# A Mamba block with a mixture of experts: one of four scalings with B on GpSimd, a third buffer of scaled input, new places for the jobs

## The edit

The last of the four token blocks of xb is scaled on GpSimd, two units ahead, the other three on ScalarE, one unit ahead as before. xb has three buffers in place of two, prod five in place of six, c_wide three in place of four. The transposes of the second half of dt*u (states' second pass over the channels) move to steps 1 and 10 of the next chunk. All jobs have new steps and banks, and several results are taken up one or two steps later.

```diff
--- before.py
+++ after.py
@@ -31,39 +31,42 @@
...
 TURN_LAG = (7, 7, 6, 6) + (5,) * 28
...
-PROD_SLOTS = 6
+PROD_SLOTS = 5
+XB_SLOTS, C_SLOTS = 3, 3
+XB_POOL = (3,)
+XB_ACT = (0, 1, 2)
...
 Q_XNT = ((0,), (1,))
-Q_YG = ((2,), (4,), (10,), (11,))
-Q_GT = (10,)
-Q_XC = ((5, 6), (8, 9), (13, 14), (17, 18))
-Q_Z = ((15, 16), (19, 20), (21, 22), (23, 24))
-Q_LOGIT = (25, 26)
-Q_LOGIT_TURN = (35,)
-Q_OUT = ((29, 30), (37, 38), (43, 44), (47, 48))
+Q_YG = ((3,), (6,), (12,), (15,))
+Q_GT = (21,)
+Q_XC = ((5, 6), (14, 15), (16, 17), (21, 22))
+Q_Z = ((7, 8), (10, 11), (19, 20), (24, 25))
+Q_LOGIT = (17, 18)
+Q_LOGIT_TURN = (30,)
+Q_OUT = ((27, 28), (36, 37), (38, 39), (43, 44))
 Q_XD = (31, 32, 33, 34)
-Q_BC = (39,)
-Q_DT = ((40,), (44,), (48,), (52,))
-Q_DUT = ((55,), (57,), (61,), (62,))
-Q_MOE = ((3, 4), (4, 5), (6, 7), (12, 13), (18, 19), (26, 27), (35, 36), (40, 41),
-         (45, 46), (49, 50), (51, 52), (53, 54), (55, 56), (58, 59), (59, 60), (61, 62))
...
-Q_ACC = (38, 6)
-Q_GATE_Y = (3, 5, 12, 13)
...
-Q_SILU = 27
...
-Q_E2 = 52
...
-Q_NORM = 52
...
+Q_BC = (38,)
+Q_DT = ((39,), (41,), (47,), (53,))
+Q_DUT = ((53,), (56,))
+Q_DUT_LATE = ((1,), (10,))
+Q_MOE = ((2, 3), (4, 5), (12, 13), (23, 24), (29, 30), (41, 42), (46, 47), (48, 49), (49, 50), (50, 51), (54, 55), (56, 57), (58, 59), (59, 60), (60, 61), (61, 62))
...
+Q_ACC = (39, 7)
+Q_GATE_Y = (4, 7, 13, 16)
...
+Q_SILU = 29
...
+Q_E2 = 48
...
+Q_NORM = 32
...
@@ -209,11 +212,11 @@
         hist = sb("hist", [P, 3, DT, HIST])
         edge = sb("edge", [P, 3, DT, HIST])
         state = sb("state", [P, 3, NSTATE, DT])
-        xb = sb("xb", [P, 2, TB, HD])
+        xb = sb("xb", [P, XB_SLOTS, TB, HD])
         dA = sb("dA", [P, DT, CT])
         h = sb("h", [P, H_SLOTS, HK, CT])
         yT = sb("yT", [P, TB, HD])
-        c_wide = sb("c_wide", [P, 4, CT])
+        c_wide = sb("c_wide", [P, C_SLOTS, CT])
         prod = sb("prod", [P, PROD_SLOTS, CT])
         c_rows = nc.dram_tensor("c_rows", (RATIO, NSTATE, CT), F32).ap()
@@ -431,12 +436,15 @@
         def unit_before(slots, i):
 
             at = i - 1
-            while slots[at % STEPS] != slots[i]:
+            while slots[at % len(slots)] != slots[i]:
                 at -= 1
             return at
 
         PROD_SLOT = [i % PROD_SLOTS for i in range(STEPS)]
         X_SLOT = [q % X_BANKS for q in range(STEPS)]
+        XB_SLOT = [m % XB_SLOTS for m in range(UNITS)]
+        C_SLOT = [m % C_SLOTS for m in range(UNITS)]
+        C_LOADS = [16 * C_SLOT.count(slot) for slot in range(C_SLOTS)]
 
         def slot_before(ck):
@@ -535,9 +543,9 @@
                 if m == 0:
                     sp.wait_ge(c_stored, ck.count(16, 16))
                     apart(sp, passed)
-                wait(sp, prod_ready, ck.count(STEPS, HK * (m - 3)))
+                wait(sp, prod_ready, ck.count(STEPS, HK * (unit_before(C_SLOT, m) + 1)))
                 apart(sp, passed)
-                sp.dma_start(c_wide[:, m % 4, :], c_rows[ck.part, n:n + 1, :].to_broadcast((P, CT))).then_inc(c_loaded[m % 4], 16)
+                sp.dma_start(c_wide[:, C_SLOT[m], :], c_rows[ck.part, n:n + 1, :].to_broadcast((P, CT))).then_inc(c_loaded[C_SLOT[m]], 16)
 
             def steps(ck, has_back=True, has_front=True, has_norm=True, has_steps=True):
                 f, b, g = ck.step(1), ck.step(-1), ck.step(2)
@@ -668,10 +676,24 @@
                 m, kk = i // HK, i % HK
                 pool.wait_ge(scan_done, ck.count(STEPS, i + 1))
                 if kk == 0:
-                    pool.wait_ge(c_loaded[m % 4], ck.count(4 * UNITS, 16 * (m // 4 + 1)))
+                    pool.wait_ge(c_loaded[C_SLOT[m]], ck.count(C_LOADS[C_SLOT[m]], 16 * (m // C_SLOTS + 1)))
                 wait(pool, prod_turned, ck.count(STEPS, unit_before(PROD_SLOT, i) + 1))
-                pool.tensor_tensor(prod[:, PROD_SLOT[i], :], h[:, m % H_SLOTS, kk, :], c_wide[:, m % 4, :],
+                pool.tensor_tensor(prod[:, PROD_SLOT[i], :], h[:, m % H_SLOTS, kk, :], c_wide[:, C_SLOT[m], :],
                                    ALU.mult).then_inc(prod_ready, 1)
+
+            def scale_b(ck, m, t):
+
+                half, n = m // NSTATE, m % NSTATE
+                if n == 0 and half == 0:
+                    pool.wait_ge(duT_ready, ck.count(2, t // 2 + 1))
+                    pool.wait_ge(bc_ready, ck.count(1, 1))
+                if n == 0 and half == 1:
+                    pool.wait_ge(duL_ready, ck.count(2, t // 2 + 1))
+
+                wait(pool, x_filled, ck.count(STEPS, HK * (unit_before(XB_SLOT, m) + 1)))
+                apart(pool, passed)
+                pool.tensor_scalar(xb[:, XB_SLOT[m], t, :], duT[:, t, half * HD:(half + 1) * HD], bc[:, ck.part, t, n:n + 1],
+                                   1.0, ALU.mult, ALU.mult).then_inc(xb_pool, 1)
 
             def save_state(ck, pair):
@@ -689,6 +711,10 @@
                         multiply_c(ck, q)
                         if q % 4 == 3:
                             save_state(ck, q // 4)
+                    m = q // HK + 2
+                    if q % HK == 0 and (has_steps if m < UNITS else has_front):
+                        for t in XB_POOL:
+                            scale_b(ck if m < UNITS else f, m % UNITS, t)
                     if has_back:
                         for k in range(DT):
                             if q == Q_GATE_Y[k]:
@@ -758,43 +784,55 @@
                 if q == Q_E2:
                     act.wait_ge(gate_chain, f.count(N_GATE, len(Q_TOP2)))
                     act.activation(gs[:, 4, :], gs[:, 3, :], ACT.Exp).then_inc(e2_ready, 1)
-                if q == Q_XD[-1] + 2:
+                if q == Q_XD[-1] + 3:
                     bank = take(f, (XDBL, 0))
                     wait(act, c_stored, f.count(16))
                     act.copy(bcT, bank[XR:XW, :]).then_inc(xd_ready, 1)
                     act.copy(xdR[0:XR, :], bank[0:XR, :]).then_inc(xdH_ready, 1)
-                if q == Q_BC[0] + 2:
+                if q == Q_BC[0] + 3:
                     bank = take(f, (BC, 0))
                     act.copy(bc[:, f.part, :, :], bank[:, 0:TB * NSTATE].rearrange("p (t x) -> p t x", t=TB)).then_inc(bc_ready, 1)
                 for k in range(DT):
-                    if q == Q_DT[k][-1] + 2:
+                    if q == Q_DT[k][-1] + 3:
                         bank = take(f, (DELTA, k))
                         if k == 0:
 
                             wait(act, dA_ready, f.count(STEPS, -STEPS))
                         act.activation(dt[:, f.part, k, :], bank[:], ACT.Exp, bias=b_dt[:, k:k + 1]).then_inc(v_ready, 1)
-                    if q == Q_DT[k][-1] + 5:
+                    if q == Q_DT[k][-1] + 7:
                         act.wait_ge(vmin_ready, f.count(DT, k + 1))
                         act.activation(dt[:, f.part, k, :], dt[:, f.part, k, :], ACT.Ln, bias=1.0).then_inc(ln_ready, 1)
-                for j in range(TB):
-                    if q == min(Q_DUT[j][-1] + 2, STEPS - 1):
-                        half, t = j // 2, 2 * (j % 2)
+                for j in range(2):
+                    if q == Q_DUT[j][-1] + 3:
                         bank = take(f, (DUT, j))
 
-                        wait(act, xb_ready, f.count(TB * UNITS, (half - 1) * TB * NSTATE))
-                        act.copy(duT[:, t:t + 2, half * HD:(half + 1) * HD], bank[:].rearrange("p (t d) -> p t d", t=2)).then_inc(duT_ready, 1)
+                        wait(act, xb_act, f.count(len(XB_ACT) * UNITS, -len(XB_ACT) * NSTATE))
+                        wait(act, xb_pool, f.count(len(XB_POOL) * UNITS, -len(XB_POOL) * NSTATE))
+                        act.copy(duT[:, 2 * j:2 * j + 2, 0:HD], bank[:].rearrange("p (t d) -> p t d", t=2)).then_inc(duT_ready, 1)
+
+            def take_late(ck, q):
+                for j in range(2):
+                    if q == Q_DUT_LATE[j][-1] + 3:
+                        act.wait_ge(side_filled, side_count(ck, (DUT_LATE, j)))
+
+                        wait(act, xb_act, ck.count(len(XB_ACT) * UNITS))
+                        wait(act, xb_pool, ck.count(len(XB_POOL) * UNITS))
+                        act.copy(duT[:, 2 * j:2 * j + 2, HD:2 * HD],
+                                 bank_of((DUT_LATE, j))[:].rearrange("p (t d) -> p t d", t=2)).then_inc(duL_ready, 1)
 
             def scale_b(ck, m, t):
 
                 half, n = m // NSTATE, m % NSTATE
-                if n == 0:
-                    act.wait_ge(duT_ready, ck.count(TB, 2 * half + t // 2 + 1))
+                if n == 0 and half == 0:
+                    act.wait_ge(duT_ready, ck.count(2, t // 2 + 1))
                     act.wait_ge(bc_ready, ck.count(1, 1))
-                if t == 0:
-
-                    wait(act, x_filled, ck.count(STEPS, HK * (m - 1)))
-                act.activation(xb[:, m % 2, t, :], duT[:, t, half * HD:(half + 1) * HD], ACT.Identity,
-                               scale=bc[:, ck.part, t, n:n + 1]).then_inc(xb_ready, 1)
+                if n == 0 and half == 1:
```

(123 more changed lines are left out.)

## The computation

```python
xn = _layernorm(x)
h = xn @ fc1_w.T + fc1_b
xc, z = jnp.split(h @ in_proj_w.T, 2, axis=-1)
u = silu(causal 4-tap convolution of xc, weights conv_w, + conv_b)
dt_low, Bm, Cm = jnp.split(u @ x_proj_w.T, [16, 32], axis=-1)
dt = softplus(dt_low @ dt_proj_w.T + dt_proj_b)
def step(hstate, t):
    dA = exp(dt_t[..., None] * A)
    hstate = dA * hstate + (dt_t * u_t)[..., None] * B_t[:, None, :]
    y_t = einsum('bdn,bn->bd', hstate, C_t)
y = (ys + u * D) * silu(z)
mamba = (y @ out_proj_w.T) @ fc2_w.T + fc2_b
x = x + mamba + moe(xn)
```

## Where the time went without the edit

| | value |
|---|---|
| time, median of 3 | 4411.32 us (4405.44 to 4411.32) |
| the profiled execution's own time | 4408.36 us |
| its span | 4406.4 us |
| TensorE busy | 3850.2 us (87%) |
| ScalarE busy | 3714.6 us (84%) |
| VectorE busy | 3629.3 us (82%) |
| GpSimd busy | 3215.3 us (73%) |
| scan, VectorE, 2048 | 2586.7 us, 1272 ns each |
| prod, GpSimd, 2048 | 2616.4 us, 1285 ns each |
| xb, ScalarE, 4096 | 1843.6 us, 499 ns each |
| dA, ScalarE, 2048 | 1461.8 us, 714 ns each |
| xb's transposes, TensorE, 8192 | 1300.3 us |

### Profiler output for the unedited kernel

One profiled execution on the slowest core, in us unless ns is written; L12 is line 12 of the kernel. 1 busy time (PEld: TensorE's weight loads), 2 busy tenths in 40 slices (PEclk: granted clock), 3 DMA queues, 4 the chain that ended last, 5 costly groups with the idle time before them and its releaser, 6 DMA issues.

```text
span 4406.4 us, 90889 instructions
## 1 busy us (share of the span) xinstructions
PE 3850.2 (87%) x24616; PEld 3199.7 (73%) x24616; DVE 3629.3 (82%) x4936; ACT 3714.6 (84%) x7321; POOL 3215.3 (73%) x3418
## 2 busy tenths in 40 slices
PE   4888988888888889888888889898888898888988
PEld 2677777777777777777777777777777777777777
DVE  2888978888888888887888788897888888888986
ACT  2988888888888888888988889888888888888886
POOL 1777877777777777776777677787777777777876
PEclk7999999999999999999999999999999999999999
DMA  2222222222222222222222222222222222222222
GB/s 65 73 73 79 79 77 72 74 76 79 76 75 76 71 79 77 79 73 69 80 79 76 71 79 76 76 79 78 70 77 74 79 76 73 78 73 77 74 75 63
DMA packets 210658, 331.00 MB, mean 75 GB/s; under 512 B 25449, under 2 KB 78194, under 8 KB 210082
## 3 DMA queue, kind: packets, MB, share of 16 engines
q1 hardware_dynamic: 210082, 324.37, 23.7%
HBM read 306.46 MB, written 17.83 MB: 74 GB/s over the span
## 4 chain that ended last, share of the span: by engine, by line
PE 49%; issue 17%; ACT 16%; DVE 12%; POOL 4%; DVEq 1%; ACTq 0%; SPq 0%; POOLq 0%; DMA 0%
PE ps_j L1073 22%; PE ps_x L1184 14%; PE ps_a L1195 10%; ACT xb L796 6%; DVE h L1015 6%; ACT dA L819 3%; POOL prod L673 2%; DVE u L941 2%; ACT sz L832 1%; DVE acc L1003 1%; ACT L728 1%; ACT L757 1%; PE ps_j L1140 1%; POOL wide L658 1%; ACT sz L828 1%
## 5 line engine op out<-in xcount | busy, mean ns | idle before, releaser
L673 POOL TENSOR_TENSOR prod<-h,c_wide 128x512 f32<-128x512 f32 x2048 | 2616.4, 1285 | 925.3 <-DVE h L1015 865.6
L1015 DVE TENSOR_TENSOR_SCAN h<-dA,state,ps_x 128x512 f32<-128x512 f32 x2048 | 2586.7, 1272 | 642.7 <-PE ps_x L1184 329.3
L796 ACT ACTIVATE xb<-duT,bc 128x256 f32<-128x256 f32 x4096 | 1843.6, 499 | 262.1 <-PE ps_x L1184 259.7
L1184 PE MATMUL ps_x<-ident,xb 128*128 128x128 f32 x8192 | 1300.3, 283 | 396.0 <-ACT xb L796 303.5
L1184 PEld LDWEIGHTS ps_x<-ident,xb 128*128 128x128 f32 x8192 | 1014.1, 145 | 802.8 <-issue 425.0
L819 ACT ACTIVATE dA<-dt,A 128x512 f32<-128x512 f32 x2048 | 1461.8, 714 | 22.7 <-DVE h L1015 21.5
L1195 PE MATMUL ps_a<-ident,prod 128*128 128x128 f32 x8192 | 1253.0, 280 | 0.7 <-POOL prod L673 0.5
L1073 PE MATMUL ps_j<-w_exp,xnT 128*128 128x512 f32 x3072 | 974.2, 428 | 64.4 <-DVE acc L1003 40.4
L1195 PEld LDWEIGHTS ps_a<-ident,prod 128*128 128x128 f32 x8192 | 994.7, 145 | 1.2 <-POOL prod L673 0.7
L1073 PEld LDWEIGHTS ps_j<-w_exp,xnT 128*128 128x128 f32 x3072 | 538.3, 196 | 158.6 <-DVE acc L1003 48.0
L1003 DVE SCALAR_TENSOR_TENSOR acc<-ps_j,gates,acc 128x256 f32<-128x256 f32 x1024 | 472.7, 467 | 32.0 <-PE ps_j L1073 29.3
(11 more groups left out here) (123 smaller groups left out, 2336.0 us busy)
## 6 DMA issues: line engine op xcount, KB each, us to landing
c_wide<-c_rows SPq DMA_DIRECT2D x1024, 256.0 KB, 3.1
xin<-in_L_attn_x_dram SPq DMA_DIRECT2D x32, 512.0 KB, 4.5
acc<-in_L_attn_x_dram SPq DMA_DIRECT2D x32, 512.0 KB, 3.8
out_dram<-acc SPq DMA_DIRECT2D x128, 128.0 KB, 1.7
h<-in_L_attn_in_proj_w_dram SPq DMA_DIRECT2D x1, 1024.0 KB
dt<-in_L_ffn_We_dram SPq DMA_DIRECT2D x1, 1024.0 KB
u<-in_L_ffn_We_dram SPq DMA_DIRECT2D x1, 1024.0 KB
c_rows<-small SPq DMA_DIRECT2D x32, 32.0 KB, 2.4
```

The lines of the kernel that those rows point to most:

```text
L673: pool.tensor_tensor(prod[:, PROD_SLOT[i], :], h[:, m % H_SLOTS, kk, :], c_wide[:, m % 4, :], ALU.mult).then_inc(prod_ready, 1)
L796: act.activation(xb[:, m % 2, t, :], duT[:, t, half * HD:(half + 1) * HD], ACT.Identity, scale=bc[:, ck.part, t, n:n + 1]).then_inc(xb_rea ...
L1015: dve.tensor_tensor_scan(h[:, m % H_SLOTS, kk, :], dA[:, q % DT, :], ps_x[X_SLOT[q]][:], state[:, slot_before(ck), n, k:k + 1], ALU.mult, ...
L1184: last = pe.transpose(ps_x[X_SLOT[q]][:, t * P:(t + 1) * P], xb[:, m % 2, t, kk * P:(kk + 1) * P], ident[:])
```

## On the chip

Change in run time: -8.7%.

The changed kernel takes 4025.08 us (median of 4, 4024.96 to 4031.79) against 4409.63 us: 385 us less, a ratio of 0.9133 with a 95% interval of 0.9117 to 0.9149. The profiled execution took 4031.79 us, its span is 4030.0 us.

What follows compares the result with a forecast made beforehand. The prediction took the ring of waits around the scan as the bound, no engine being full. Recovering 9 us a chunk less 3 for GpSimd, net 6 times 32, written as 195, took 4411 to about 4215 us, range 4060 to 4390.

Steps and rivals of the forecast that it cites:

- the ring of waits around the scan: Claimed bound of the kernel, no engine being full: the scan loses 329 us to transposes of xb, 268 us to dA.
- The step that failed in size: Per chunk, 9 of the 17 us VectorE loses around the silu and the Ln recovered, less 3 for GpSimd: net 6.
- three stretches: In one chunk, VectorE works 8.89 of 15 us at the silu, 6.90 of 14 behind it, 9.09 of 13 at the Ln.
- The step that failed in cause: Moving 1024 of 4096 scalings off ScalarE, 499 ns each, saves it 16 us a chunk; later Ln and third buffer help.
- no lead at the silu: First hole in the chunk: ScalarE is full, 14.70 of 15 us, while VectorE works only 8.89.
- the third xb buffer lets ScalarE run ahead: At ScalarE's scaling of xb, an extra buffer was said to let it run ahead; no separate size given.
- the Ln at the end of the softplus, taken two steps later: ScalarE's Ln, waiting 258 us in all for GpSimd's clamp, moves from five steps after its matmul to seven.
- The hole behind the silu: Stretch just after the silu: granted clock 0.67, VectorE works 6.90 of 14 us; no separate price for the clock.
- GpSimd's price: GpSimd's 32 scalings at 559 ns add 18 us to about 100 a chunk; most fits its idle time.
- the 3 us a chunk to give back: Deduction per chunk for GpSimd's added scaling and one prod buffer less, with the transposes' lag unchanged.

## Looking back

### Why the prediction was wrong in size and cause

The forecast was 4215 us with a range from 4060 to 4390; the time was 4025 us, below the range. Faster was right; the gain was 385 us where 195 were forecast, and the cause given for it was not the main one. **The main cause is the new places of most jobs, with the steps at which their results are taken up: without them the same split and buffers took 4462 us, 1.0% more than before. The third xb buffer is worth 73 us and the split 38 us, and both need those places.**

- That the ring of waits around the scan bounds the kernel, and no engine's sum, was right: the scans' own time stayed at 2587 us, and their idle time fell by 410 us.
- The step that failed in size: VectorE was said to lose 17 us a chunk in three stretches (at the silu, behind it, and around step 50); 9 were counted as recovered, less 3 for GpSimd, which makes 6 net (times 32 that is 192 us, written as 195). The scan's idle time at steps 27 to 36 and 50 fell from 15.9 to 1.6 us, so 14 came back and not 9. Elsewhere 2.9 us opened and 1.9 closed. The net was 13 us of idle time a chunk, and 12 us of the time.
- The step that failed in cause: the gain was put down to 16 us a chunk less work on ScalarE, with the third buffer and the later Ln. With all four token blocks scaled on ScalarE again, and everything else as changed, the kernel took 4063 us: nine tenths of the gain stay. The prediction read the change as a shift of load, and the new steps, most of the diff, had no term in its sum. The split alone, put into the old places with its buffers, would have been a loss, so that the direction came out right owes little to the reason given.
- That ScalarE has no lead at the silu was right, and it is what the change mends. ScalarE finishes the dA of that step 1.9 us ahead of its scan in the kernel before and 5.2 us after, and the scan's idle time there fell from 5.4 to 1.2 us a chunk, by an estimate from these two numbers 134 us in all. The lead is 4.4 us without the split, 3.1 with two xb buffers, and 3.1 with the split and three buffers in the old places: taken out of the changed kernel one at a time, the places and the buffer cost it about 2 us each, the split less than 1.
- That the third xb buffer lets ScalarE run ahead was right: with two buffers the changed kernel took 4098 us, 73 us more, and ScalarE's wait for the transposes rose from 109 to 581 us. In the sum it had no term.
- That the Ln at the end of the softplus, taken two steps later, stops waiting for GpSimd's clamp was right: taken two steps sooner in the changed kernel it costs 39 us. But the long waits there had another root in the old places. GpSimd's dt*u at step 46 overwrites what the last output job reads, and waits until VectorE has taken that job at step 49. In one chunk GpSimd stood for 4.7 us, the clamp came late, ScalarE waited 5.9 us, the scan 3.9. With two output jobs moved two and three steps, the kernel before took 4319 us, 93 us less. The change holds the same repair: its last output job is taken at step 45, ahead of dt*u at step 46. The wait that named the output, 140 us, stood in the list of waits and was not followed.
- The hole behind the silu was seen with its clock of 0.67, but its price was not told apart. Eighteen matmuls a chunk of no use in TensorE's idle time at the silu, in the kernel before, saved 82 us: the half clock there costs about that much, and 4.2 of the 6.9 us a chunk stay. The Trainium skill, TensorE: Matmul & The Clock Gate, section "What's actually happening", says that the clock follows how busy TensorE has been. The trace agrees: behind an idle time of 5.2 us the clock is at half, and where matmuls filled that time the lower clock that begins there fell from 238 to 7 us.
- GpSimd's price was too high: 559 ns was taken from a scaling with two scalars, and 490 ns were measured. Of the 3 us a chunk to give back at most 2 show: TensorE waits 60 us in all for GpSimd's xb. The Trainium skill, GPSIMD Engine Reference, section "Engine selection", calls one-input elementwise work on GpSimd roughly line rate and two-input work about half of VectorE's speed. The trace agrees on two inputs: GpSimd's product of 128x512 takes 1285 ns and VectorE's subtraction of 128x512 takes 667. With one input GpSimd is faster, 615 ns for the clamp of 128x512 and 490 for the scaling of 128x256; whether that is line rate no run here shows.

What stays open is which of the new places gives ScalarE its lead at the silu. The norm statistics alone are not it: beside the silu in the kernel before they changed nothing (4411 us). Taken from there in the changed kernel, with the rest of the norm, they cost 74 us, and the lead was still 4.7 us. The jobs of the z projection and the convolution were not moved alone, and no run has the new places without both the split and the third buffer. Nor do the parts add up: 93 and 82 us were measured in the old places, 73, 39, 38 and 74 in the new ones.

### What to carry to other kernels

When engines run in program order and all are 80 to 90% busy, look in the list of waits for one that repeats once an iteration and name both ends; two output jobs a few steps too late cost 2% here. Ahead of a long stretch on one engine, such as the silu, compare that engine's lead with the length of the stretch. Relieving the fullest engine can gain nothing while another in-order engine holds it up, so test the relief in the old schedule and the new schedule without the relief. An edit that is mostly numbers is not a detail beside the one that reads like an idea.

### What the runs showed of the hardware

Work that is thrown away made a kernel faster: 576 matmuls more on TensorE raised the mean granted clock from 0.945 to 0.972 and took 82 us off. GpSimd scales 128x256 by a scalar for each partition in 490 ns, as fast as ScalarE does (499 ns), and the products beside it hardly slowed, from 1285 to 1293 ns.

A busier GpSimd lengthened some of VectorE's work. The small operations of the expert gate took 268 us on VectorE in place of 189, which is more than the 62 us by which its busy time grew. One of them, a product of two inputs of 128x4, took 1076 ns on average in place of 450. In 63 of its 64 executions in the two profiles it ended 10 to 30 ns behind the two-input GpSimd operation that was running when it began; a subtraction of the same size took 135 ns where none was running.
